# A graph layer's edge stage and dense stage: first indices copied on chip, small loads on a second queue

## The chip, the cores and the metric

The kernel runs on one core of a Trainium2 chip. The core has five engines with an instruction stream each: TensorE (PE, matrix products; weight loads are shown apart as PEld), VectorE (DVE), ScalarE (ACT), GpSimd (POOL) and SyncE (SP). SyncE only issues transfers; ScalarE and GpSimd can issue them too. Transfers run on 16 DMA engines beside all of these. Engines wait for each other and for transfers through semaphores. The metric is the device time of one execution in microseconds (us); smaller is better.

## The reference

One layer of a graph network over 6250 nodes of 256 numbers and 100000 edges, sorted by target node:

```python
xn = _layernorm(x)
x = x + gnn(xn, src, dst) + linear_attention(xn)
x = x + moe(_layernorm(x))

# gnn: q, k, v, skip = four products of xn with 256 x 256 weights (+ bias), 4 heads of 64
alpha = sum(q[dst] * k[src]) / 8
a     = softmax of alpha over the edges of one target node
out   = segment_sum(a * v[src], dst) + skip
h     = _layernorm(xn + out) * ln1_g + ln1_b
gnn   = _layernorm(h + gelu(h @ W1 + b1) @ W2 + b2) * ln2_g + ln2_b

# moe: 8 experts, each token goes to the best 2 of softmax(token @ router)
out   = tokens + sum over e of combine[:, e] * (gelu(tokens @ w1[e] + b1[e]) @ w2[e] + b2[e])
```

## The kernel before

The kernel runs six stages one after the other, with a barrier between any two: constants, `node_phase` (projections of all nodes, key and value rows `kv_rows` and skip rows written to HBM), `step_tables` (the edges cut into steps), `edge_phase`, `dense_phase`, `expert_phase` and `combine_phase`. The change touches the edge stage and the dense stage, and in both only their beginning.

**Edge stage.** The 100000 edges are worked off in 440 steps of 256 edges (two sets of 128, one edge per partition); 8 steps are a chunk, and there are 55 chunks. Five chunks are one trip of the loop (`RING` = 5); the first trip and the last are written out. For each step GpSimd gathers 2 x 128 rows of 516 numbers from `kv_rows` by an indirect DMA (L998); the row numbers stand in `idx`, a ring of five chunks of 128 x 16 integers. The gathered rows go to `kv`, a ring of 20 steps, so GpSimd may run up to 20 steps ahead of the last use of a row. TensorE spreads the query rows to the edges (L1207) by a one-hot matrix `ohT`, which VectorE makes (L1026) from `rb`, the step rows: for each half chunk the target node of every edge, loaded from HBM to all 128 partitions (L979). VectorE multiplies query and key rows (`prod`, L1034) and sums them (`score`, L1040), the softmax follows once per chunk on several engines, ScalarE weights the value rows (L1149), and TensorE and VectorE add them into `slots`, one slot of 125 nodes at a time (L1218, L1055).

The row numbers of all steps lie in SBUF already when the stage begins: `st.src`, 128 x 880 integers, made by the stage before. SyncE copies each chunk's 16 columns of them into `idx` by a DMA from SBUF to SBUF (L975), in its queue ahead of that chunk's two loads of step rows, and each of these waits until the half of `rb` that it overwrites has been used. GpSimd waits for the chunk's index load (`s_idx`, L995) ahead of its first gather. At the stage's beginning ScalarE's queue still holds the rest of the query parts (`slots<-query_parts`, L814), which the stage before has issued.

**Dense stage.** 50 tiles of 125 nodes are taken in 25 groups of two. For each group SyncE loads three tiles of 125 x 512 numbers: skip rows `s1`, attention queries `qm` and the input `xt` (`load`, L1383); each has two buffers. VectorE divides the sums of the edge stage, adds the skip rows and takes mean and variance (`hidden_1`), GpSimd makes the reciprocal root, and VectorE scales and shifts (`hidden_2`, with the rows `ln1_g` and `ln1_b`) to `h`. TensorE turns `h` and `qm` (L1752), multiplies by the mixing matrix (L1788), W1 (L1795) and W2 (L1769), ScalarE applies the gelu between the two with the bias columns `bf1`. VectorE finishes the group in `tokens_1` to `tokens_3`; in its order `hidden_1` of group g+1 stands inside the body of group g, between `tokens_1` and `tokens_2` of group g-1. So `tok` of the first group, which TensorE turns in the body of the second, comes behind `hidden_1` of the third group in VectorE's order.

At the stage's beginning SyncE issues, in this order: the three loads of the first group, six rows of 256 numbers spread to 125 partitions (`ln1_g`, `ln1_b`, `b2`, `ln2_g`, `ln2_b`, `gamma`; 128,000 bytes each), the router's weights `wr`, the columns `bf1` (1024 single numbers), the second group's loads, W1 and W2 (1 MiB each, 128 partitions), and per expert two matrices (256 KiB each, 128 partitions) and two biases spread to 125 partitions. The third group's loads come behind all of these. The eight small loads count up one semaphore, `s_c`; TensorE, ScalarE, GpSimd and VectorE wait for all eight (`16 * NSMALL`) ahead of their work, VectorE only behind its copy of the turned router weights. TensorE waits for W1 and W2 (`s_w`) ahead of its first turn.

Of the kernel before, what the change touches and what calls it, by code (L numbers as in the profile page):

```python
# [27 lines left out]
P = 125  # L28
# [26 lines left out]
SPC = 8  # L55
# [5 lines left out]
T = 2 * SPC  # L61
# [5 lines left out]
RING = 5  # L67
# [9 lines left out]
def ds(start, size):  # L77
    return bass.ds(start, size)


def wait(eng, sem, value):

    if isinstance(value, int) and value <= 0:
        return
    eng.wait_ge(sem, value)  # L85
# [821 lines left out]
def edge_phase(nc, c, st, kv_d):  # L907
# [6 lines left out]
    with ExitStack() as ctx:  # L914
# [56 lines left out]
        @block.sync  # L971
        def _(sp):
            def load_rows(k):
                wait(sp, S["scored"], (k.c - RING + 1) * SPC)
                sp.dma_start(idx[:, k.ring, :], st.src[:, ds(k.c * T, T)]).then_inc(s_idx[k.ring], 16)  # L975
                for u in range(2):

                    wait(sp, S["onehotT"], k.c * SPC - SPC // 2 + u * (SPC // 2))
                    sp.dma_start(rb[:, u, :, :].rearrange("p s e -> p (s e)"),  # L979
                                 st.row_d[ds(k.c * SPC + u * (SPC // 2), SPC // 2), :].rearrange("s e -> (s e)")  # L980
                                 .partition_broadcast(128)).then_inc(s_rb[u], 16)

            chunk_turns(sp, load_rows)
# [22 lines left out]
        def _(dve):  # L1006
            cnt = Count(dve, S["link"])
            for a in (RF0, RF1, RB0, RB1):
                cnt.mark(dve.memset(row[:, a, :], NEG))
# [299 lines left out]
def dense_phase(nc, c, xp, w, s1_d, qm_d):  # L1309
# [6 lines left out]
    with ExitStack() as ctx:  # L1316
# [65 lines left out]
        def _(sp):  # L1382
# [8 lines left out]
            for k, name in enumerate(("ln1_g", "ln1_b", "b2", "ln2_g", "ln2_b")):  # L1391
                sp.dma_start(rows[:, k, :], w["L0_gnn_" + name].partition_broadcast(P)).then_inc(s_c, 16)
            sp.dma_start(rows[:, GAM, :], w["L0_mix_gamma"].partition_broadcast(P)).then_inc(s_c, 16)
            sp.dma_start(wr[:, :], w["L0_ffn_router_w"]).then_inc(s_c, 16)
            with nc.allow_non_contiguous_dma("biases by column, a few KB"):
                sp.dma_start(bf1[:, :], w["L0_gnn_b1"].rearrange("(f p) -> p f", p=128)).then_inc(s_c, 16)
            load(Group(0, 1))
            sp.dma_start(W1[:, :, :], w["L0_gnn_W1"].rearrange("(c p) n -> p c n", p=128)).then_inc(s_w, 16)
            sp.dma_start(W2[:, :, :], w["L0_gnn_W2"].rearrange("(c p) n -> p c n", p=128)).then_inc(s_w, 16)
            for e in range(NE):  # L1400
# [97 lines left out]
        def _(dve):  # L1498
# [198 lines left out]

            dve.wait_ge(S["wrT_psum"], 1)
# [5 lines left out]
            hidden_1(Group(0, 0))  # L1704
# [4 lines left out]
        def _(act):  # L1709
            act.wait_ge(s_c, 16 * NSMALL)  # L1710
# [480 lines left out]
```

## Time and profile before

| | us |
|---|---|
| median of 3 runs | 2601.37 (2599.82 to 2601.8) |
| profiled execution | 2596.55 |
| its span, first to last instruction | 2594.4 |
| VectorE busy | 1986.4 (77% of the span) |
| TensorE busy | 2049.0 (79%) |
| GpSimd busy | 1461.9 (56%) |
| ScalarE busy | 1334.1 (51%) |

The profile is one execution, the table above its busy times. The stages follow each other in the span: the edge stage lies between about 417 and 1675 us, the dense stage begins at 1675.73 with SyncE's first load. Shares over the whole span mix stages with different limits, so the rows below are from stretches of single stages. "<-" behind an idle time names what ended it; "issue" is time in which an engine waited for nothing that the profile shows. A DMA share of 1 is all 16 DMA engines busy; it can read a little over 1.

### The profile page before, as it was taken

To read this page: it belongs to the slowest core of one execution; us is meant where nothing else is said; L and a number is where in the kernel's file an instruction comes from. 1 tells how busy PE (TensorE), PEld (TensorE's weight loads), DVE (VectorE), ACT (ScalarE), POOL (GpSimd) and SP (SyncE) were. 2 spreads that over 40 slices of the span, in tenths; PEclk is the share of its full clock that TensorE was granted. 3 is DMA by queue.
4 is the path that set the end of the run, shared out by engine and by line. 5 is a ranking of instruction groups with operands and counts; after the bars stand their busy time and mean duration, and the time that the engine had idled before them with its cause. 6 is when DMAs were issued, how large, how long until landed. Compare 5 with 4: busy or idle time off the path is not lost. (4 is left out here: it accounts for less than half of the span.)

```text
span 2594.4 us, 54008 instructions
## 1 busy us (share of the span) xinstructions
PE 2049.0 (79%) x10080; PEld 1422.6 (55%) x10081; DVE 1986.4 (77%) x6027; ACT 1334.1 (51%) x4876; POOL 1461.9 (56%) x1664
## 2 busy tenths in 40 slices
PE   7999855788787787877878787659999996588880
PEld 3444433455555555555545555448888885366660
DVE  5777433899999999999999999638888886344446
ACT  2333310577777777777777777714444442122220
POOL 3555203777676676766667677126777777244440
PEclk9999976899999999998899999879999998799995
DMA  4555229887777777777777777252222222233339
GB/s 136 158 156 156 79 60 211 234 230 224 208 223 208 208 225 208 222 207 214 217 209 222 211 222 225 62 169 64 70 70 71 62 79 54 75 98 92 100 85 299
DMA packets 229810, 410.08 MB, mean 158 GB/s; under 512 B 55496, under 2 KB 139948, under 8 KB 229600
## 3 DMA queue, kind: packets, MB, share of 16 engines
q0 software_dynamic: 97024, 259.51, 35.7%
q1 hardware_dynamic: 109402, 121.42, 15.5%
q10 hardware_dynamic: 23174, 27.16, 4.0%
q14 instruction: 178, 1.46, 0.2%
q8 instruction: 32, 0.52, 0.1%
HBM read 336.59 MB, written 70.71 MB: 157 GB/s over the span
## 5 line engine op out<-in xcount | busy, mean ns | idle before, releaser
L998 POOL DMA_INDIRECT e_kv<-kv_rows,e_idx x880 | 837.7, 952 | 378.2 <-issue 193.4
L1149 ACT ACTIVATE e_wv<-e_kv,e_ex 128x65 f32<-128x65 f32 x3520 | 864.0, 337 | 22.5 <-issue 22.5
L1218 PE MATMUL e_pa<-e_wv,e_oh 128*125 128x260 f32 x1760 | 517.0, 419 | 42.2 <-DVE slots L1055 28.2
L1207 PE MATMUL e_pq<-slots,e_ohT 125*128 x2640 | 409.6, 292 | 72.4 <-DVE e_ohT L1026 53.9
L1207 PEld LDWEIGHTS e_pq<-slots,e_ohT 125*128 125x128 bf16 x2640 | 245.2, 102 | 258.6 <-issue 193.4
L1218 PEld LDWEIGHTS e_pa<-e_wv,e_oh 128*125 128x125 f32 x1760 | 315.1, 200 | 118.5 <-ACT e_wv L1149 65.2
L1034 DVE TENSOR_TENSOR e_prod<-e_pq,e_kv 128x512 f32<-128x512 f32 x440 | 297.5, 676 | 24.6 <-DMA e_kv<-kv_rows,e_idx 20.6
L1040 DVE TENSOR_REDUCE e_score<-e_prod 128x8 f32<-128x512 f32 x440 | 298.5, 678 | 4.4 <-issue 3.3
L1915 POOL DMA_INDIRECT expert_rows<-m_y,m_dest x108 | 127.5, 1180 | 188.8 <-DVE m_y L1997 181.9
L1055 DVE SCALAR_TENSOR_TENSOR slots<-slots,e_keep,e_pa 125x260 f32 x440 | 209.4, 476 | 14.2 <-PE e_pa L1218 8.3
L1769 PE MATMUL d_pffn<-d_W,d_fT 128*125 128x256 f32 x800 | 186.6, 382 | 0.0
L1018 DVE TENSOR_TENSOR e_oh<-iota,e_row 128x250 f32<-128x250 f32 x440 | 178.2, 405 | 3.0 <-issue 2.2
L1795 PE MATMUL d_ph<-d_hT,d_W 128*128 128x250 f32 x800 | 173.1, 374 | 0.0
L1769 PEld LDWEIGHTS d_pffn<-d_W,d_fT 128*125 128x125 f32 x800 | 147.2, 189 | 20.1
L1795 PEld LDWEIGHTS d_ph<-d_hT,d_W 128*128 128x128 f32 x800 | 142.4, 189 | 27.0
L1450 POOL DMA_INDIRECT token_rows<-d_tok,d_idx x100 | 126.5, 1265 | 28.9 <-issue 25.7
L1026 DVE TENSOR_SCALAR e_ohT<-e_rb,lane 125x256 bf16<-125x256 bf16 x440 | 134.3, 306 | 9.8 <-DMA e_rb<-step_rows 9.8
L1725 ACT ACTIVATE d_fT<-d_ph,d_bf 128x250 f32<-128x250 f32 x200 | 93.8, 469 | 89.4 <-PE d_ph L1795 89.4
L1984 DVE TENSOR_TENSOR m_hid<-m_pu,x_be 125x256 f32<-125x256 f32 x108 | 45.9, 425 | 109.4 <-PE m_pt L2053 44.0
L2031 ACT ACTIVATE m_hid<-m_hid 125x256 f32<-125x256 f32 x108 | 45.0, 417 | 164.3 <-DVE m_hid L1984 164.3
L2062 PE MATMUL m_pu<-x_We,m_tkT 128*125 x432 | 118.5, 397 | 0.5 <-issue 0.5
L1170 ACT ACTIVATE e_seg<-e_seg 68x128 f32<-68x128 f32 x55 | 17.0, 309 | 184.9 <-DVE e_seg L1093 184.9
(289 smaller groups left out, 3429.6 us busy)
## 6 DMA issues: line engine op xcount, KB each, us to landing
e_rb<-step_rows SPq DMA_DIRECT2D x110, 256.0 KB
e_kv<-kv_rows,e_idx POOLq DMA_INDIRECT x880, 3.8
m_tk<-token_rows SPq DMA_DIRECT2D x108, 126.0 KB
kv_rows<-n_kv SPq DMA_DIRECT2D x50, 225.8 KB
f_ya<-expert_rows SPq DMA_DIRECT2D x25, 448.0 KB
query_parts<-n_qp ACTq DMA_DIRECT2D x50, 168.0 KB
slots<-query_parts ACTq DMA_DIRECT2D x5, 1680.0 KB
n_xt<-in_x_dram SPq DMA_DIRECT2D x25, 250.0 KB
```

The lines of the kernel that those rows point to most:

```text
L998: pool.indirect_dma_start(out=kv[:, r, j, :], out_offset=None, in_=kv_d[:, :], in_offset=bass.IndirectOffsetOnAxis(ap=idx[:, k.ring, 2 * s ...
L1018: dve.tensor_tensor(oh[:, s % OR, :, :], c.iota[0:EP, 0:P].unsqueeze(1).broadcast_to([EP, 2, P]), st.row[:, ds((k.c * SPC + s) * 2, 2)].un ...
L1026: dve.tensor_scalar(ohT[:, s % OR, :, :], rb[0:P, s // (SPC // 2), s % (SPC // 2), :].rearrange("p (j e) -> p j e", j=2), c.lane[0:P, 0:1] ...
L1034: dve.tensor_tensor(prod[:, :, :], pq[s % 2][0:EP, :].rearrange("p (j d) -> p j d", j=2), kv[:, k.place(s, KVR), :, 0:D], ALU.mult).then_i ...
L1040: dve.tensor_reduce(score[:, k.ring, :, 2 * s:2 * s + 2].rearrange("p h j -> p j h"), prod[:, :, :].rearrange("p j (h d) -> p j h d", h=H) ...
L1055: dve.scalar_tensor_tensor(slot, slot, st.keep[:, ds(q, 1)], pa[s % 2][0:P, 0:SLOT], ALU.mult, ALU.add).then_inc(S["added"], 1)
L1149: m = act.activation(w4[:, j, h, :], kv[:, k.place(s, KVR), j, D + h * VH:D + (h + 1) * VH], ACT.Copy, scale=ex[:, k.ring, h, 2 * s + j:2 ...
L1207: m = pe.matmul(pq[s % 2][0:EP, j * D:(j + 1) * D], ohT[:, s % OR, j, :], c.slots[:, ds(n + 1, 1), part * D // 2:(part + 1) * D // 2] .rea ...
L1218: m = pe.matmul(pa[s % 2][0:P, 0:SLOT], oh[:, s % OR, j, :], wv[:, k.place(s, WR), j, :], start=j == 0, stop=j == 1)
L1769: x = pe.matmul(pffn[0:P, t * D:(t + 1) * D], fT[:, f, t * P:(t + 1) * P], W2[:, f, :], start=f == 0, stop=f == NF - 1)
L1795: x = pe.matmul(ph[f % 2][:, 0:2 * P], W1[:, cc, f * 128:(f + 1) * 128], hT[:, cc, :], start=cc == 0, stop=cc == KC - 1)
L1915: pool.indirect_dma_start(out=xp.y_d[:, :], out_offset=bass.IndirectOffsetOnAxis(ap=dest[:, t.place(TU):t.place(TU) + 1], axis=0), in_=y[: ...
```

## The change

In the edge stage the index columns of the first five chunks (the first trip of the loop) are no longer loaded by SyncE. VectorE copies them at the start of its stream, one instruction per chunk, and each copy adds the same 16 to the chunk's semaphore that the load did. From the sixth chunk on the load stands where it stood.

In the dense stage five of the eight small loads (`ln1_g`, `ln1_b`, `b2`, `wr`, `bf1`) are issued by ScalarE at the start of its stream; `ln2_g`, `ln2_b` and `gamma` stay on SyncE. The second group's three loads move behind W1 and W2. VectorE runs `hidden_1` of the first group ahead of its copy of the router's weights and of its wait for the small loads.

```diff
         def _(sp):
             def load_rows(k):
-                wait(sp, S["scored"], (k.c - RING + 1) * SPC)
-                sp.dma_start(idx[:, k.ring, :], st.src[:, ds(k.c * T, T)]).then_inc(s_idx[k.ring], 16)
+                if not isinstance(k.c, int) or k.c >= RING:
+                    sp.wait_ge(S["scored"], (k.c - RING + 1) * SPC)
+                    sp.dma_start(idx[:, k.ring, :], st.src[:, ds(k.c * T, T)]).then_inc(s_idx[k.ring], 16)
                 for u in range(2):
...
         def _(dve):
             cnt = Count(dve, S["link"])
+            for r in range(RING):
+                dve.tensor_copy(idx[:, r, :], st.src[:, r * T:(r + 1) * T]).then_inc(s_idx[r], 16)
             for a in (RF0, RF1, RB0, RB1):
...
             load(Group(0, 0))
-            for k, name in enumerate(("ln1_g", "ln1_b", "b2", "ln2_g", "ln2_b")):
+            for k, name in ((LG2, "ln2_g"), (LB2, "ln2_b")):
                 sp.dma_start(rows[:, k, :], w["L0_gnn_" + name].partition_broadcast(P)).then_inc(s_c, 16)
             sp.dma_start(rows[:, GAM, :], w["L0_mix_gamma"].partition_broadcast(P)).then_inc(s_c, 16)
-            sp.dma_start(wr[:, :], w["L0_ffn_router_w"]).then_inc(s_c, 16)
-            with nc.allow_non_contiguous_dma("biases by column, a few KB"):
-                sp.dma_start(bf1[:, :], w["L0_gnn_b1"].rearrange("(f p) -> p f", p=128)).then_inc(s_c, 16)
-            load(Group(0, 1))
             sp.dma_start(W1[:, :, :], w["L0_gnn_W1"].rearrange("(c p) n -> p c n", p=128)).then_inc(s_w, 16)
             sp.dma_start(W2[:, :, :], w["L0_gnn_W2"].rearrange("(c p) n -> p c n", p=128)).then_inc(s_w, 16)
+            load(Group(0, 1))
...
+            hidden_1(Group(0, 0))
             dve.wait_ge(S["wrT_psum"], 1)
...
             dve.wait_ge(s_c, 16 * NSMALL)
-            hidden_1(Group(0, 0))
             hidden_2(Group(0, 0))
...
         def _(act):
+            for k, name in ((LG1, "ln1_g"), (LB1, "ln1_b"), (FB2, "b2")):
+                act.dma_start(rows[:, k, :], w["L0_gnn_" + name].partition_broadcast(P)).then_inc(s_c, 16)
+            act.dma_start(wr[:, :], w["L0_ffn_router_w"]).then_inc(s_c, 16)
+            with nc.allow_non_contiguous_dma("biases by column, a few KB"):
+                act.dma_start(bf1[:, :], w["L0_gnn_b1"].rearrange("(f p) -> p f", p=128)).then_inc(s_c, 16)
             act.wait_ge(s_c, 16 * NSMALL)
```

SyncE's queue at the start of the edge stage, before (x2 counts equal rows in a row; `step_rows` at L805 is the last transfer of the stage before):

```order
L805 DMA step_rows<-t_rowq 110x4x256
L742 UNCONDITIONAL_BRANCH
L971 UNCONDITIONAL_BRANCH
L975 DMA e_idx<-e_src 128x16
L979 DMA e_rb<-step_rows 128x1024 x2
```

Here an index load stands ahead of each chunk's two loads of step rows. The same queue and place with the change:

```order
L971 UNCONDITIONAL_BRANCH
L980 DMA e_rb<-step_rows 128x1024 x10
L716 UNCONDITIONAL_BRANCH
L716 ISA
L976 ISA
L976 DMA e_idx<-e_src 128x16
```

The first load of step rows stands first now, and the first index load comes with the loop, for the sixth chunk.

VectorE's stream at the same place, with the change (before, the memsets stood first):

```order
L1006 UNCONDITIONAL_BRANCH
L1010 COPY e_idx<-e_src 128x16 x5
L1012 MEMSET e_rows 1x70 x4
L1013 MEMSET e_score 128x20
L1015 TENSOR_SCALAR e_upto<-iota,lane 128x128 x2
L1029 TENSOR_SCALAR e_ohT<-e_rb,lane 125x256 x3
```

The five copies stand ahead of everything that VectorE does in the stage.

SyncE's queue at the start of the dense stage, before (`d_s` is the skip rows, `d_W` is W1 and W2, `d_bf` the bias columns; of the rows named `ln_g` and `ln_b` the first are ln1's, the second ln2's):

```order
L1387 DMA d_xt<-in_x_dram 125x2x256
L1392 DMA d_rows<-in_L_gnn_ln_g_dram 125x256
L1392 DMA d_rows<-in_L_gnn_ln_b_dram 125x256
L1392 DMA d_rows<-in_L_gnn_b_dram 125x256
L1392 DMA d_rows<-in_L_gnn_ln_g_dram 125x256
L1392 DMA d_rows<-in_L_gnn_ln_b_dram 125x256
L1393 DMA d_rows<-in_L_mix_gamma_dram 125x256
L1394 DMA d_wr<-in_L_ffn_router_w_dram 8x256
L1396 DMA d_bf<-in_L_gnn_b_dram 128x8x1
L1387 DMA d_s<-skip_rows 125x2x256
L1387 DMA d_qm<-mixq_rows 125x2x256
L1387 DMA d_xt<-in_x_dram 125x2x256
```

W1 comes behind the last of these. The same queue and place with the change:

```order
L1390 DMA d_xt<-in_x_dram 125x2x256
L1395 DMA d_rows<-in_L_gnn_ln_g_dram 125x256
L1395 DMA d_rows<-in_L_gnn_ln_b_dram 125x256
L1396 DMA d_rows<-in_L_mix_gamma_dram 125x256
L1397 DMA d_W<-in_L_gnn_W_dram 128x2x1024
L1398 DMA d_W<-in_L_gnn_W_dram 128x8x256
L1390 DMA d_s<-skip_rows 125x2x256
L1390 DMA d_qm<-mixq_rows 125x2x256
L1390 DMA d_xt<-in_x_dram 125x2x256
L1401 DMA x_We<-in_L_ffn_w_dram 128x2x256
```

Before, eleven loads stand between the first group's and W1; now three do, and the second group's stand behind W2.

## Rows read from the trace of the kernel before

**Rows 1.** Timeline, start of the edge stage: start us, us, engine, line, operation [idle before].

```profile
417.33 0.60 SPq L975 DMA_DIRECT2D e_idx<-e_src  x1
...
417.41 0.12 DVE L1009 MEMSET e_rows<- 1x70 f32 x1 [1.42 <-PEq L2167]
...
428.24 1.20 POOL L998 DMA_INDIRECT e_kv<-kv_rows,e_idx  x1 [10.80 <-DMA e_idx<-e_src]
428.30 0.68 DVE L1026 TENSOR_SCALAR e_ohT<-e_rb,lane 125x256 bf16<-125x256 bf16 x3 [9.78 <-DMA e_rb<-step_rows]
...
432.24 0.95 POOL L998 DMA_INDIRECT e_kv<-kv_rows,e_idx  x1 [0.30 <-issue]
...
436.13 0.69 DVE L1034 TENSOR_TENSOR e_prod<-e_pq,e_kv 128x512 f32<-128x512 f32 x1 [7.15 <-DMA e_kv<-kv_rows,e_idx]
...
467.25 0.94 POOL L998 DMA_INDIRECT e_kv<-kv_rows,e_idx  x1 [0.30 <-issue]
...
472.46 0.69 DVE L1034 TENSOR_TENSOR e_prod<-e_pq,e_kv 128x512 f32<-128x512 f32 x1 [2.17 <-DMA e_kv<-kv_rows,e_idx]
```

**Rows 2.** Waits, 412 to 482 us: engine and line, waited for: us, times, longest.

```profile
DVE e_prod L1034 <- DMA e_kv<-kv_rows,e_idx: 19.1, 7, 7.1
```

**Rows 3.** Windows, edge stage in its rhythm: busy (instructions) of PE, PEld, DVE, ACT, POOL.

```profile
482.00:1640.00 1158.00, 920.34 (x5080) 617.57 (x5079) 1092.92 (x2886) 880.12 (x3775) 796.81 (x837) 0.94 0.76 216
```

**Rows 4.** Waits of VectorE, 482 to 1640 us.

```profile
DVE e_prod L1034 <- DMA e_kv<-kv_rows,e_idx: 1.5, 1, 1.5
```

**Rows 5.** Windows: the last three columns are granted clock, DMA share, GB/s.

```profile
418.00:428.00 10.00, 0.00 (x0) 0.00 (x0) 0.52 (x5) 0.00 (x0) 0.00 (x0) 0.50 0.80 159
460.00:480.00 20.00, 11.95 (x64) 8.23 (x65) 14.98 (x38) 7.60 (x34) 15.13 (x17) 0.74 0.83 245
1678.00:1692.00 14.00, 0.00 (x0) 0.00 (x0) 0.00 (x0) 0.00 (x0) 0.00 (x0) 0.50 0.37 109
1694.00:1702.00 8.00, 0.00 (x0) 0.00 (x0) 6.53 (x16) 0.00 (x0) 2.18 (x3) 0.50 1.06 269
```

**Rows 6.** Timeline, start of the dense stage.

```profile
1675.73 0.29 SPq L1387 DMA_DIRECT2D d_s<-skip_rows  x1
...
1677.06 2.10 SPq L1392 DMA_DIRECT2D d_rows<-in_L_gnn_ln_g_dram  x1
...
1686.75 2.36 SPq L1387 DMA_DIRECT2D d_s<-skip_rows  x1
...
1692.33 0.38 PE L1743 MATMUL d_pl<-ident,d_wr 8*128 8x8 f32 x2 [17.57 <-DMA d_bf<-in_L_gnn_b_dram]
1692.75 0.17 DVE L1699 COPY d_wrT<-d_pl 128x16 f32<-128x16 f32 x1 [17.29 <-PE d_pl L1743]
...
1698.80 0.69 DVE L1543 TENSOR_TENSOR d_h<-d_h,d_rows 125x512 f32<-125x512 f32 x1
...
1705.84 0.69 DVE L1543 TENSOR_TENSOR d_h<-d_h,d_rows 125x512 f32<-125x512 f32 x1
...
1707.07 1.10 PE L1752 MATMUL d_pT<-ident,d_qm 125*128 125x125 f32 x4 [14.36 <-DMA d_W<-in_L_gnn_W_dram]
...
1723.68 0.59 PE L1752 MATMUL d_pT<-ident,d_h 125*128 125x125 f32 x4
...
1739.03 0.69 DVE L1532 TENSOR_TENSOR d_rh<-d_rh,d_s 125x512 f32<-125x512 f32 x1 [10.14 <-DMA d_s<-skip_rows]
...
1746.54 1.09 PE L1752 MATMUL d_pT<-ident,d_tok 125*128 125x125 f32 x4 [8.60 <-DVE d_tok L1514]
```

**Rows 7.** DMA queues, 12 to 20 us (q1 SyncE's, q10 ScalarE's): packets, MB, share.

```profile
q1 hardware_dynamic: 443, 0.58, 19.8%
q10 hardware_dynamic: 392, 0.39, 13.8%
```

**Rows 8.** DMA queues, 420 to 422 us.

```profile
q10 hardware_dynamic: 278, 0.41, 90.1%
q1 hardware_dynamic: 46, 0.09, 14.5%
```

## The prediction

> **What bounds the kernel now.** I read the page's busy shares and its chain of waits first. The chain covers only the last stage, where finished rows are summed and stored, and the change touches nothing there; so I went to the two places the diff touches and read the timeline of each: the start of the edge stage and the start of the dense stage.
>
> Start of the edge stage [rows 1]. SyncE issues the first index load at 417.33 us; GpSimd's first gather starts at 428.24, after 10.80 us of waiting for that load. VectorE has waited 9.78 us by then too: its first one-hot table starts at 428.30, when the first step rows have landed. From 428.24 the gathers follow each other every 1.25 us (the fourth starts at 432.24, the thirty-second at 467.25: 28 gathers in 35.01 us). VectorE's first product needs the first four gathers and starts at 436.13; up to 472.46 it waits for gathered rows seven times, 19.1 us in total [rows 2], so this start-up is paced by the gathers. After it they are no bound: from 482 to 1640 us VectorE is busy 1092.92 of 1158 us [rows 3] and waits for gathered rows once, for 1.5 us [rows 4]. A stage that is bound by VectorE for 1158 us carries a start-up shift to its end unchanged.
>
> Start of the dense stage [rows 6]. Everything waits for loads: TensorE for the small rows until 1692.33, then for W1 and W2 until 1707.07, 14.36 us; VectorE then for the skip rows of the third group of nodes until 1739.03, 10.14 us; and TensorE, after one more chain on VectorE, until 1746.54, 8.60 us. Of the waits the third group's ends last, and the steady rhythm starts from it.
>
> **The edge part.** Five loads of 8 KB leave SyncE's queue and five VectorE copies take their place, in front of its memsets. A copy of 128 x 16 elements took 0.17 us (from PSUM, the nearest row [rows 6]); VectorE enters the stage at 417.41, so the first indices are ready at about 417.58. With the 0.3 us that GpSimd spends ahead of each gather (1.25 us spacing less 0.95 us duration) the first gather starts at 417.9 instead of 428.24: 10.4 us earlier. The five copies, under 1 us together, lie in VectorE's wait for the step rows, which lasts until 428.30. Were that cover gone they would cost that 1 us. Bounds of the gather start: 417.7 (copy at no cost) and 418.6 (all five copies ahead of it), so a shift of 9.6 to 10.5 us.
>
> Whether the data keep pace is the open cost. Between 418 and 428 us the transfer engines still move 159 GB/s [rows 5], 1.59 MB: the last query parts and the first step rows. The early gathers now share with these. To serve the thirty-second gather at its new time (467.25 less 10.4 = 456.9, rows on VectorE 5.2 us later as before, 462.1) they must move those 1.59 MB, 32 gathers of 128 x 516 x 4 bytes (8.45 MB) and four further step-row loads of 0.26 MB (1.05 MB): 11.1 MB from 418 us. At 269 GB/s, what a filled stretch moved at a share of 1.06 [rows 5], that takes 41.2 us, to 459.2, and with the 2.9 us that lay between the end of the fourth gather (432.24 + 0.95) and its use at 436.13 it is there at 462.1: just in time. At the 245 GB/s that 460 to 480 moved at a share of only 0.83 it would be 45.3 us, a use at 466.2, and a shift of 6.3 us; scaled to a share of 1.06, those 245 are 313 GB/s, and there is slack. I take the full 10.4 us, since the row with 245 was limited by GpSimd's rhythm and not by the transfers; the ends are 6.3 and 10.5.
>
> Is VectorE then late instead? Its path from 436.13 to 472.46 is 36.3 us, of which 12.0 are waits for gathers after the first (19.1 less 7.1), so 24.3 us of its own. From a first product as late as 436.13 it would still be at that point at 460.4, ahead of 462.1. The gathers stay the bound, and the shift is theirs.
>
> **The dense part.** Three row loads, the router's and the bias columns' move from SyncE's queue to ScalarE's, and the second group's three loads go behind W1 and W2. What decides is which resource these loads wait in. A load whose tile has 125 rows uses about a third of the transfer engines: while only such loads run, 1678 to 1692, the share is 0.37 and the rate 109 GB/s, while with W1, W2 and the first expert's matrices in flight, 128 rows each, it is 1.06 and 269 GB/s [rows 5]. And a second queue does not add a second third: between 12 and 20 us both queues carry traffic, almost all of it 125-row loads, and their shares, 19.8% and 13.8%, sum to 33.6% [rows 7]. Where a fully busy set reads 1.06, 0.336 is 0.32 of 16 engines, that is five, and 125 is 5 x 25. The Trainium skill (DMA: Bandwidth & Descriptors, sections "Why a DMA increments its semaphore by 16 and not by 1" and "Issuing engines are not separate DMA queues") speaks against this part of the change: such a load is spread over the largest k up to 16 that divides its dims, always the lowest-numbered k, and a second issuing queue adds no engines; 125 gives k = 5, and by that rule the move to ScalarE's queue is worth 0, where two independent queues would make it rival A's 6.1 us. The trace agrees, with 33.6% for both queues together.
>
> So I count what five engines move ahead of the third group's skip rows: first group 0.77 MB, six rows 0.77, second group 0.77, 5/16 of W1 and W2 0.66, 5/16 of the expert matrices 1.31, the expert biases 2.05, the skip rows 0.26, together 6.6 MB. At 109 GB/s that is 60 us; the trace has 63.3 (1675.73 to 1739.03 [rows 6]). The change reorders this list and takes nothing off it: the third group lands as late after the stage's start as before. Gain at the point that counts: 0. In detail: W1 and W2 no longer stand behind the second group's 0.77 MB and land 0.77 / 109 = 7.0 us earlier, at 1700.1 in the old stage's time; h of the first group, ready at 1699.49 even at the old pace, is not later than that; TensorE starts 7 us earlier; and VectorE's wait for the third group grows from 10.1 to about 17 us, TensorE's from 8.6 to about 15.6. The second group's rows land later, by the 0.66 MB of W1 and W2 on the five engines, 6 us: its h, ready at 1706.53 before, is then ready at 1712.5, and TensorE turns it at 1723.68 less 7, 1716.7, so 4 us cover the move; without them the cost would be hidden in the longer wait for the third group all the same. Moving hidden_1 of the first group up gains nothing at that point for the same reason. Bounds: a gap of 1 us on the five engines (a loss of 1), or the whole 7.0 us.
>
> **Sum.** Edge -10.4, dense 0. Against the profiled execution, 2596.55 us (span 2594.4 and 2.15 around it), that is 2586.15. The median of the runs, 2601.37, lies 4.82 us above that execution, so I forecast 2591.0.
>
> **Rivals.**
> A: the dense gain survives. If SyncE's queue and not the five engines set the pace, the third group comes earlier by what leaves that queue: eight small loads took 9.69 us to issue (1677.06 to 1686.75 [rows 6]), five of them 6.1 us. For it: the issues do take about a microsecond each. Against: the 33.6% for two queues, and the 60 us that the five engines' bytes explain. 2591.0 - 6.1 = 2584.9.
> B: the early gathers bring little. If they get nothing before 428 us and 245 GB/s after, 9.5 MB take 38.8 us, a use at 469.7, a shift of 2.8: 2598.6. For it: between 420 and 422 the queue that came second, SyncE's, had 14.5% of the engines while ScalarE's, already filled, had 90.1% [rows 8]. Against: the share of 0.83 leaves room.
> C, the other side: the gathers starve the step rows. At 211 GB/s (0.264 MB each 1.25 us) of the 245 they leave 34 GB/s, and the 1.59 MB take 47 us, until 465. VectorE starts its first product no earlier than that, and with 24.3 us of its own passes the point of 472.46 at 489.3: 16.8 us later than before, 2618. It decides once the first product is later than 448.2 (472.46 less 24.3). Against: a filled queue kept its share against a newcomer [rows 8]. The Trainium skill (DMA: Bandwidth & Descriptors, section on queues, rings and completion order) says that each engine takes its queues in turn, packet by packet; by that rule the step rows would get at least a third and C could not happen; the trace shows turns of 90.1 to 14.5, not even ones, so I leave C a small chance.
>
> **How the numbers follow.** Forecast 0.67, A 0.13, B 0.15, C 0.05. A measurement here can tell about 0.2%, 5.2 us, from no change. Faster: forecast, A, and a little of B, 0.82. Same: the rest of B, 0.13. Slower: C, 0.05. The forecast's own range is a shift of 6.3 to 10.5 and about 1 us of run-to-run spread: 2590 to 2596. To hold 8 in 10 with A and part of B: 2583.5 to 2598.0.
>
> **What would show it.** Right: no wait of GpSimd for indices, first gather at about 417.9; fewer than seven waits for gathered rows only if they were queued; the thirty-second gather at about 457 and the product behind it at about 462; the edge stage's end and the dense stage's first load 10.4 us earlier. In the dense stage, counted from its first load: TensorE's wait for W1 and W2 over 24 us after it instead of 31.3, VectorE at the third group's rows still 63 us after it, with a wait near 17 us. Wrong: the third group 57 us after the start (A), a first product later than 436 with the thirty-second gather's rows near 470 (B), or step rows after 445 (C).

## The result, and the profile after

The changed kernel took 2589.3 us (median of 7 runs, 2585.91 to 2590.8), the kernel before, measured again beside it, 2598.11 us (7 runs, 2594.75 to 2601.8). The ratio is 0.9961, 95% interval 0.995 to 0.9973: faster by 7 to 13 us. The profiled execution took 2590.09 us with a span of 2588.0, against 2596.55 and 2594.4.

The start of the edge stage, timeline of the changed kernel (answers to [rows 1]):

```profile
417.21 0.17 DVE L1010 COPY e_idx<-e_src 128x16 int32<-128x16 int32 x1 [1.38 <-PEq L2172]
417.64 0.41 DVE L1010 COPY e_idx<-e_src 128x16 int32<-128x16 int32 x4 [0.26 <-issue]
...
426.83 0.68 DVE L1029 TENSOR_SCALAR e_ohT<-e_rb,lane 125x256 bf16<-125x256 bf16 x3 [8.07 <-DMA e_rb<-step_rows]
430.18 0.69 DVE L1037 TENSOR_TENSOR e_prod<-e_pq,e_kv 128x512 f32<-128x512 f32 x1 [2.68 <-DMA e_kv<-kv_rows,e_idx]
...
462.50 0.69 DVE L1037 TENSOR_TENSOR e_prod<-e_pq,e_kv 128x512 f32<-128x512 f32 x1 [2.35 <-DMA e_kv<-kv_rows,e_idx]
```

GpSimd in the same stretch, the first and the thirty-second gather:

```profile
418.38 1.29 POOL L999 DMA_INDIRECT e_kv<-kv_rows,e_idx  x1 [1.10 <-DVE e_idx L1010]
...
457.56 0.98 POOL L999 DMA_INDIRECT e_kv<-kv_rows,e_idx  x1 [0.30 <-issue]
```

A copy takes 0.17 us; the first gather starts 1.00 us behind the first copy's end, 9.86 us earlier than in [rows 1]. The gathers keep their rhythm, the thirty-second comes at 457.56 (467.25 before), and the product that waits for its rows at 462.50. The step rows are not starved: VectorE has them at 426.83, its first product at 430.18. Waits of the stretch 405 to 482 us (against the 19.1 us of [rows 2]; columns: us, times, longest):

```profile
DVE e_prod L1037 <- DMA e_kv<-kv_rows,e_idx: 12.5, 7, 2.7
```

The start of the dense stage, timelines of SyncE's queue, VectorE and TensorE (answers to [rows 6]):

```profile
1660.89 0.29 SPq L1390 DMA_DIRECT2D d_s<-skip_rows  x1
...
1662.23 4.98 SPq L1395 DMA_DIRECT2D d_rows<-in_L_gnn_ln_g_dram  x1
...
1673.53 6.43 SPq L1390 DMA_DIRECT2D d_s<-skip_rows  x1
...
1686.38 1.09 PE L1757 MATMUL d_pT<-ident,d_qm 125*128 125x125 f32 x4 [5.03 <-DMA d_W<-in_L_gnn_W_dram]
...
1727.32 0.69 DVE L1532 TENSOR_TENSOR d_rh<-d_rh,d_s 125x512 f32<-125x512 f32 x1 [18.64 <-DMA d_s<-skip_rows]
...
1734.83 1.10 PE L1757 MATMUL d_pT<-ident,d_tok 125*128 125x125 f32 x4 [17.09 <-DVE d_tok L1514]
```

Call S the stage's first load. S is at 1660.89, 14.84 us earlier than in [rows 6]: 5 us more than the first gather. W1 and W2 end TensorE's wait at S+25.5 (S+31.3 before). But the third group's skip rows end VectorE's at S+66.4 (S+63.3 before), and its wait is 18.64 us instead of 10.14. So the trace shows two things beside the expected shift: something more was gained inside the edge stage, and the third group came 3.1 us later in the dense one. The experiments look for both.

The extra gain lies where one trip of the edge loop ends and the next begins. VectorE then idles for several us with no wait that the profile shows. Waits of VectorE for "issue", 482 to 1640 us, the kernel before and the changed one:

```profile
DVE e_fix L1106 <- issue: 28.2, 8, 3.9
```

```profile
DVE e_fix L1109 <- issue: 23.6, 8, 3.3
```

Eight such places, 4.6 us less in all. A DMA queue of its own is busy in the one looked at here: queues of the kernel before from 666 to 671 us, round the stall of 3.84 us that ends at 670.37:

```profile
q0 software_dynamic: 213, 0.68, 46.4%
q14 instruction: 4, 0.03, 1.9%
```

The queue named "instruction" carries, by its name, code. The Trainium skill (Runtime: NRT & Kernel Launch, section "Instruction fetch mechanics") states that a taken branch whose target lies outside what the engine holds of its code makes it fetch the target's page before it goes on; the stall at the loop's return, with 4 packets on that queue, agrees. The row doesn't tell which engine's code these packets are, so that VectorE waits for its own is argued and not shown.

### The profile page after: what moved, and what is told of

It is laid out like the page before. It is cut to its first block and busy times, and to the rows that moved or that the text cites. A ratio compares the mean times of both kernels' runs of the same rounds, so it can differ in the third digit from the quotient of the medians.

```text
span 2588.0 us, 54009 instructions
## 1 busy us (share of the span) xinstructions
PE 2051.9 (79%) x10080; PEld 1425.4 (55%) x10081; DVE 1985.7 (77%) x6032; ACT 1334.2 (52%) x4876; POOL 1461.3 (56%) x1664
## 5 line engine op out<-in xcount | busy, mean ns | idle before, releaser
L1037 DVE TENSOR_TENSOR e_prod<-e_pq,e_kv 128x512 f32<-128x512 f32 x440 | 297.4, 676 | 20.2 <-DMA e_kv<-kv_rows,e_idx 12.5
L1450 POOL DMA_INDIRECT token_rows<-d_tok,d_idx x100 | 126.8, 1268 | 28.9 <-issue 25.7
L2067 PE MATMUL m_py<-x_We,m_hidT 128*125 x432 | 113.7, 386 | 0.0
```

What stands on the lines that cost most here:

```text
L1037: dve.tensor_tensor(prod[:, :, :], pq[s % 2][0:EP, :].rearrange("p (j d) -> p j d", j=2), kv[:, k.place(s, KVR), :, 0:D], ALU.mult).then_i ...
L2067: x = pe.matmul(out, lhsT[:, cc, :], weights[:, ds(e, 1), cc, :].rearrange("p a d -> p (a d)"), start=cc == 0, stop=cc == KC - 1)
```

## The experiments

Differences below are of medians, against the kernel before on the same chip; in brackets the 95% interval of the ratio. My theory: the first gathers' start carries through the edge stage; the dense part is worth about nothing, since both queues' 125-row loads use the same five DMA engines. Rivals: part of the gain comes from the dense stage (SyncE's issues set the pace); or from something beside the gathers.

**The edge part alone**, with the dense stage as before:

```diff
-                wait(sp, S["scored"], (k.c - RING + 1) * SPC)
-                sp.dma_start(idx[:, k.ring, :], st.src[:, ds(k.c * T, T)]).then_inc(s_idx[k.ring], 16)
+                if not isinstance(k.c, int) or k.c >= RING:
+                    sp.wait_ge(S["scored"], (k.c - RING + 1) * SPC)
+                    sp.dma_start(idx[:, k.ring, :], st.src[:, ds(k.c * T, T)]).then_inc(s_idx[k.ring], 16)
...
+            for r in range(RING):
+                dve.tensor_copy(idx[:, r, :], st.src[:, r * T:(r + 1) * T]).then_inc(s_idx[r], 16)
```

> Only the edge part of the change (five index copies by VectorE); the dense stage is loaded as before. Theory (the gathers start 10 us earlier and the stage, bound by VectorE, carries that through; the dense part is worth nothing or a loss of up to 3 us): first gather at 418.4 us, first product at about 430, 32nd gather at about 457.6, and the whole kernel 9 to 13 us faster than before, at least as fast as the changed kernel. The third group's rows then stand 63.3 us after the dense stage's first load, as before. The changed kernel's trace also showed 4.6 us more gained at the boundaries of the loop's trips: if that belongs to the edge part, the dense stage starts 14 to 15 us earlier here too; if it is spread from run to run, about 10. Rival (a good part of the gain comes from the dense stage): 3 to 6 us faster only.

2585.49 us, 11.7 faster [0.9941, 0.9965]; first gather at 417.50, S at 1660.16, third group at S+63.0. By medians the edge part is worth more than the whole change, though the intervals, 9 to 15 and 7 to 13 us, overlap.

**The dense part alone**: of the changed kernel, the edge part taken back.

```diff
-                if not isinstance(k.c, int) or k.c >= RING:
-                    sp.wait_ge(S["scored"], (k.c - RING + 1) * SPC)
-                    sp.dma_start(idx[:, k.ring, :], st.src[:, ds(k.c * T, T)]).then_inc(s_idx[k.ring], 16)
+                wait(sp, S["scored"], (k.c - RING + 1) * SPC)
+                sp.dma_start(idx[:, k.ring, :], st.src[:, ds(k.c * T, T)]).then_inc(s_idx[k.ring], 16)
...
-            for r in range(RING):
-                dve.tensor_copy(idx[:, r, :], st.src[:, r * T:(r + 1) * T]).then_inc(s_idx[r], 16)
```

> Only the dense part (five small loads on ScalarE's queue, W1 and W2 ahead of the second group); the edge stage starts as before. Theory (five engines serve the 125-row loads of both queues, so reordering is worth nothing at the third group): within 3 us of before, the third group's rows 63 to 66.5 us after the stage's first load, W1 and W2 at 24 to 26 us. The 3.1 us that the changed kernel's third group came later is the price of the slow first 7 us with two queues, and shows here again: 0 to 3 us slower than before. Rival A (SyncE's issues set the pace): 5 to 6 us faster, third group at 57 us. On the loop's trips: this edge loop is the one of before, so the intervals across a boundary of trips read 25.4 to 26.0 us if the changed kernel's shorter ones (24.9 to 25.4) come with its edge code, and anything between if they are spread.

2600.24 us, 3.0 slower [1.0, 1.0019]. Its S is at 1671.73 and the third group at S+66.2:

```profile
1737.89 0.69 DVE L1529 TENSOR_TENSOR d_rh<-d_rh,d_s 125x512 f32<-125x512 f32 x1 [19.39 <-DMA d_s<-skip_rows]
```

So the late third group is the dense part's own and comes back in another kernel. The 3.0 us are less sure: their interval runs from 0 to 4.9 us. By medians -11.7 and +3.0 make -8.7, the whole measured -8.8. Rival A (5 to 6 us of gain) is out. At the trips of its edge loop, which is that of before, VectorE waited 27.8 us: the shorter stalls go with the edge code.

**One queue.** The changed kernel, the five small loads back on SyncE's queue:

```diff
+            for k, name in ((LG1, "ln1_g"), (LB1, "ln1_b"), (FB2, "b2")):
+                sp.dma_start(rows[:, k, :], w["L0_gnn_" + name].partition_broadcast(P)).then_inc(s_c, 16)
+            sp.dma_start(wr[:, :], w["L0_ffn_router_w"]).then_inc(s_c, 16)
...
             sp.dma_start(W1[:, :, :], w["L0_gnn_W1"].rearrange("(c p) n -> p c n", p=128)).then_inc(s_w, 16)
...
         def _(act):
-            for k, name in ((LG1, "ln1_g"), (LB1, "ln1_b"), (FB2, "b2")):
...
```

> The changed kernel with its five small loads back on SyncE's queue, ahead of W1 and W2, so that ScalarE's queue loads nothing at the dense stage's start; the order of W1, W2 and the second group stays as changed. Theory (both queues share five engines, a second queue gives nothing): the same time as the changed kernel within 3 us, third group 63 to 66 us after the stage's first load. If the 3.1 us later arrival is the price of two queues at once, third group at 63 us and 2 to 3 us faster than the changed kernel; if it is the price of the new order of W1 and W2, at 66 us again. Rival A (issue time on one queue counts): five issues of 1.2 us come back, W1 and W2 and the third group 6 us later than in the changed kernel.

2588.37 us, 8.8 faster than before [0.995, 0.9976], as the changed kernel. W1 and W2 at S+23.6, the third group at S+63.8 (S is 1661.01):

```profile
1724.83 0.69 DVE L1537 TENSOR_TENSOR d_rh<-d_rh,d_s 125x512 f32<-125x512 f32 x1 [18.02 <-DMA d_s<-skip_rows]
```

The five issues on SyncE's queue delay nothing; in the trace the second queue costs 2.6 us at the third group, which the runs' times can't tell from nothing. Queues of the changed kernel and of this one, from 1661 to 1669 us, the first 8 us of the stage:

```profile
DMA packets 1366, 0.65 MB, mean 82 GB/s; under 512 B 732, under 2 KB 1366, under 8 KB 1366
...
q10 hardware_dynamic: 988, 0.27, 16.0%
q1 hardware_dynamic: 378, 0.38, 14.3%
```

```profile
DMA packets 696, 0.70 MB, mean 88 GB/s; under 512 B 10, under 2 KB 696, under 8 KB 696
...
q1 hardware_dynamic: 696, 0.70, 28.8%
```

With two queues 732 small packets, nearly all from `bf1` (4 bytes each), stand among the large ones of the first loads, while SyncE's fourth issue takes 4.98 us instead of 2.30. The 0.05 MB less of these 8 us make half a us at 109 GB/s (an estimate), not 2.6. The Trainium skill (DMA: Bandwidth & Descriptors, section "Issuing engines are not separate DMA queues") says that issuing from several engines saves only the time of the issue; here the engines' share is 30.3% on two queues and 28.8% on one, which agrees.

**Only the first chunk's copy**; SyncE loads the columns of chunks 2 to 5 as before.

```diff
-                if not isinstance(k.c, int) or k.c >= RING:
+                if not isinstance(k.c, int) or k.c >= 1:
...
-            for r in range(RING):
+            for r in range(1):
```

> The changed kernel, but only the first chunk's index columns are copied by VectorE; the other four chunks' come from SyncE's loads as before. Theory (what counts is that the first chunk's 16 gathers can start): first gather at 418.4 us and the same time as the changed kernel within 2 us, since the second chunk's gathers come up 16 x 1.25 = 20 us later, at 438, when its load of some 11 us has landed. Rival (the gain needs all five copies, or comes from SyncE's queue being free for step rows): the first step rows come 1.5 us later again at 428.3, or a gap of up to 10 us opens between the 16th and the 17th gather, and the gain falls to 0 to 6 us.

2589.92 us, 7.3 faster [0.996, 0.9982], within 2 us of the changed kernel; first gather at 417.39, first step rows at 425.10, eight waits for gathered rows, 12.7 us, against the changed kernel's seven and 12.5. The first chunk's indices are what the start needs. From the dense part alone this kernel differs only by that one copy in place of the first load, and is 10.3 us faster by medians. The stalls at the loop's trips, though, are nearly those of before:

```profile
DVE e_fix L1109 <- issue: 25.3, 8, 3.7
```

**The copies without their use.** The kernel before with five copies of the same shape at the same place, into a tile that nothing reads:

```diff
...
+            for r in range(RING):
+                dve.tensor_copy(pad[:, r, :], st.src[:, r * T:(r + 1) * T])
```

> The kernel before, with five VectorE copies of the same shape into a tile that nothing reads, at the place where the changed kernel has its own; indices still come by SyncE's loads. Eight boundaries of loop trips took 205.6 and 205.2 us in the two kernels without the copies and 200.6 to 202.7 in the four with them. If the copies' place in VectorE's code is what shortens them: 200.6 to 202.7 here, the dense stage's first load 3 to 5 us earlier than in the kernel before by that alone, and the kernel 3 to 5 us faster. If the earlier gathers or the missing loads on SyncE's queue shorten them: 205 again, and the same time as before within 2 us.

2594.65 us, 2.9 faster (0.8 to 5.2) [0.998, 0.9997], with the first gather still at 424.93:

```profile
DVE e_fix L1109 <- issue: 21.7, 8, 3.0
```

Five instructions that do nothing useful ahead of VectorE's loop make the kernel faster, so some 3 us of the change's gain have nothing to do with the indices. They lie at the trips' ends, as the profiles together show (next experiment); this row alone wouldn't, since the profiled run, 2585.35 us, is the fastest of twelve. That the loop's new place in VectorE's code is what shortens the stalls is the likeliest reading, but no run shows it. (The expectations count the time from one chunk to the next across the eight ends of a trip: 205.6 us before, 201.1 in the changed kernel, 199.1 here.)

**The kernel before once more**, for a second profile.

> The kernel before once more, for a second profile of it. The first gather started at 428.24 us in its first profile, 424.32 and 424.93 in two kernels with the same index loads. If the first profile was a late one: 424 to 426 here, so that the gain of the copies is 7 us in a usual run and not 10. The eight boundaries of loop trips 205 to 206 us again; the third group at S+63.

2598.8 us. First gather and stalls (the eight trip ends take 203.1 us, less than the 205 expected):

```profile
425.27 1.20 POOL L998 DMA_INDIRECT e_kv<-kv_rows,e_idx  x1 [8.22 <-DMA e_idx<-e_src]
```

```profile
DVE e_fix L1106 <- issue: 25.7, 8, 3.5
```

Four profiles with index loads had the first gather at 428.24, 424.32, 424.93 and 425.27: the one from which I predicted was the latest. With copies it lies between 416.89 and 418.48 in ten profiles. The usual gain there is 7 us and not 10. The stall's total spreads too, 28.2 and 25.7 us in the same kernel: 25.3 to 28.2 in the four profiles with one copy or none, 21.7 to 24.9 in the ten with five. From the first gather to S it took 1245.0 to 1247.5 us in those four and 1239.8 to 1244.3 in those ten, so the gain of the five copies stands above the spread, but not far.

The dense stage of this profile (S is 1670.28) also tells what the late third group is worth. VectorE's start on the fourth group in the first profile of the kernel before, in this one and in the changed kernel:

```profile
1757.44 0.69 DVE L1532 TENSOR_TENSOR d_rh<-d_rh,d_s 125x512 f32<-125x512 f32 x1
```

```profile
1755.44 0.69 DVE L1532 TENSOR_TENSOR d_rh<-d_rh,d_s 125x512 f32<-125x512 f32 x1
```

```profile
1745.17 0.69 DVE L1532 TENSOR_TENSOR d_rh<-d_rh,d_s 125x512 f32<-125x512 f32 x1
```

That is S+81.7, S+85.2 and S+84.3, where the third group came at S+63.3, S+64.3 and S+66.4. The two profiles of one kernel differ more than the change does. TensorE's clock goes with it: after its wait (8.60, 8.13 and 17.09 us) TensorE starts again at a granted clock of 0.50, which is 1.2 of 2.4 GHz, and from S+75 to S+80 the clock was 0.97, 0.50 and 0.77 (third column from the end):

```profile
1750.73:1755.73 5.00, 5.00 (x32) 4.50 (x32) 2.52 (x8) 3.28 (x5) 3.77 (x4) 0.97 0.04 2
```

```profile
1745.28:1750.28 5.00, 5.00 (x22) 4.62 (x21) 1.34 (x4) 0.97 (x2) 4.71 (x6) 0.50 0.00 0
```

```profile
1735.89:1740.89 5.00, 5.00 (x28) 4.35 (x27) 3.11 (x11) 1.35 (x3) 3.86 (x5) 0.77 0.02 3
```

The fourth group stands at S+81.7 to 85.2 in the four profiles with the dense stage of before and at S+83.8 to 84.3 in the three with the changed one. So a loss of 3 us at the third group isn't seen beyond it.

**Third group ahead of the expert weights.**

```diff
             load(Group(0, 1))
+            load(Group(0, 2))
             for e in range(NE):
...
-                if g.within(0, NGR - 2):
+                if g.within(1, NGR - 2):
                     load(g.plus(2))
```

> The changed kernel with the third group's three loads issued right behind the second group's, ahead of the expert weights, instead of behind them. Theory (the start of the dense stage ends with the third group's skip rows, and these wait behind 6.6 MB on five engines, of which the expert matrices and biases are 3.4 MB): 3.2 MB stand ahead of them now, 30 us at 109 GB/s and 3 us for the slow start, so they are there at S+33 (S: the stage's first load), ahead of the S+47.8 at which VectorE comes to them (66.4 less its wait of 18.6). The wait of 18.6 us goes; the fourth group's skip rows are then the next that wait behind the expert loads, at about S+70, where VectorE comes at S+64, so some 6 us come back: 10 to 18 us faster than the changed kernel. Rival (another resource sets the pace, SyncE's issues or all 16 engines): the third group still at S+55 or later, and less than 8 us.

2583.83 us, 13.7 faster than before [0.9928, 0.9955], so 5 faster than the changed kernel where 10 to 18 were expected. The third group's wait is gone, and the fourth's took its place:

```profile
1709.20 0.69 DVE L1533 TENSOR_TENSOR d_rh<-d_rh,d_s 125x512 f32<-125x512 f32 x1
...
1739.74 0.69 DVE L1533 TENSOR_TENSOR d_rh<-d_rh,d_s 125x512 f32<-125x512 f32 x1 [12.97 <-DMA d_s<-skip_rows]
```

It waits 13 us and not 6, and SyncE's queue shows why: the third group's `xt` needs the first group's buffer, and while the queue stood there the expert loads behind it didn't start.

```profile
1687.80 1.99 SPq L1390 DMA_DIRECT2D d_qm<-mixq_rows  x1
1699.95 0.26 SPq L1390 DMA_DIRECT2D d_xt<-in_x_dram  x1
1700.25 0.45 SPq L1402 DMA_DIRECT2D x_We<-in_L_ffn_w_dram  x1
```

From 1690 to 1699 us the transfer engines were at a share of 0.24 (last three columns: clock, share, GB/s):

```profile
1690.00:1699.00 9.00, 9.00 (x42) 7.57 (x41) 4.63 (x16) 4.25 (x9) 4.63 (x7) 0.94 0.24 79
```

**128 partitions instead of 125** for the small rows and the expert biases:

```diff
...
-        rows = sb("rows", [P, 6, D])
+        rows = sb("rows", [128, 6, D])
...
-                    sp.dma_start(xp.be[:, k, e, :], w["L0_ffn_" + name][e, :].partition_broadcast(P)).then_inc(xp.loaded, 16)
+                    sp.dma_start(xp.be[:, k, e, :], w["L0_ffn_" + name][e, :].partition_broadcast(128)).then_inc(xp.loaded, 16)
...
```

> The changed kernel with the six small rows and the sixteen expert bias rows broadcast to 128 partitions instead of 125 (three rows more, which nothing reads); order and queues as changed. Theory (125 rows use five of 16 engines, 128 rows all): what five engines carry ahead of the third group's skip rows falls from 6.6 to about 4.7 MB, 43 us and 3 for the slow start, so these are there at S+46 instead of S+66.4, just as VectorE comes to them; share of the engines near 1.0 instead of 0.34 while the biases load; 10 to 18 us faster than the changed kernel. Rival (the low share is the descriptors' size or the queue's own, not the row count): bytes grow by 2%, third group at S+66 to 68, no gain.

2572.96 us, 24.6 faster than before [0.9889, 0.9918], 16 faster than the changed kernel, for 2.4% more bytes in these loads. The third group comes at S+50.7 (S is 1659.70):

```profile
1710.43 0.69 DVE L1532 TENSOR_TENSOR d_rh<-d_rh,d_s 125x512 f32<-125x512 f32 x1 [7.34 <-DMA d_s<-skip_rows]
```

That is 15.7 us earlier, where 1.9 MB (11/16 of the 0.77 MB of small rows and the 2.05 MB of biases) taken off the five engines at 109 GB/s make 18. SyncE's queue while it issues only expert matrices and biases, in the changed kernel from 1690 to 1710 us and here from 1680 to 1700:

```profile
q1 hardware_dynamic: 4037, 3.92, 66.1%
```

```profile
q1 hardware_dynamic: 5479, 5.23, 88.6%
```

The rival (the share is low for the packets' size or the queue's sake) is out: the queue is the same and so is the packets' mean size (0.97 and 0.95 KB), only the rows' count differs. By the rule of the Trainium skill named in the prediction (DMA: Bandwidth & Descriptors, section "Why a DMA increments its semaphore by 16 and not by 1") 128 partitions go to 16 engines and 125 to five; the trace agrees, with 88.6% against 66.1%.

**`wr` and `bf1` on SyncE's queue, three row loads on ScalarE's.**

```diff
+            sp.dma_start(wr[:, :], w["L0_ffn_router_w"]).then_inc(s_c, 16)
+            with nc.allow_non_contiguous_dma("biases by column, a few KB"):
+                sp.dma_start(bf1[:, :], w["L0_gnn_b1"].rearrange("(f p) -> p f", p=128)).then_inc(s_c, 16)
             sp.dma_start(W1[:, :, :], w["L0_gnn_W1"].rearrange("(c p) n -> p c n", p=128)).then_inc(s_w, 16)
...
         def _(act):
-            act.dma_start(wr[:, :], w["L0_ffn_router_w"]).then_inc(s_c, 16)
...
```

> The changed kernel with the router's weights and the bias columns (elements of 4 bytes) back on SyncE's queue ahead of W1 and W2; the three row loads stay on ScalarE's queue. With one queue (all five on SyncE's) the third group came at S+63.8, with two at S+66.0 to 66.4. If the 4-byte elements on the second queue are what costs (they slow the first 8 us): S+63.3 to 64.3 here. If two queues at once cost it, whatever they carry: S+65.5 to 66.5. In time: 0 to 3 us faster than the changed kernel.

2585.42 us, 12.1 faster than before [0.9941, 0.9967], 3 faster than the changed kernel by medians, with overlapping intervals; third group at S+65.1, between the 63.8 of one queue and the 66.0 to 66.4 of two. Its first 8 us, from 1660.26 to 1668.26:

```profile
DMA packets 632, 0.63 MB, mean 79 GB/s; under 512 B 12, under 2 KB 632, under 8 KB 632
```

With hardly a small packet they run at 79 GB/s, as slowly as the 80 of the changed kernel in the 8 us from its own S (88 with one queue), and SyncE's fourth issue takes 4.88 us. So the slow first 8 us and the long issue go with the second queue and not with small packets. What makes up the rest of the 2.6 us stays open.

**Width, on one queue and in the old order.** The one-queue kernel, and the edge part alone, each with the diff of the 128 partitions:

> 128 partitions and one queue: the changed kernel with its five small loads back on SyncE's queue ahead of W1 and W2, and all broadcasts 128 partitions wide; the third group's loads behind the expert weights as changed. The second queue cost 2.2 to 2.6 us at the third group where the rows were 125 wide. If that price stays: third group at S+48 to 49 instead of S+50.7, 2 us faster than with 128 partitions on two queues. If it comes from the narrow rows alone: no difference within 2 us.

> The edge part and the 128-partition broadcasts, with the dense stage's loads in the order and on the queue of the kernel before (W1 and W2 behind the second group). Theory (with the five engines relieved, the third group comes at S+48 to 51 in either order, and W1 and W2 are then what TensorE waits for): the new order of W1 and W2 may now be worth something, up to the 5 us by which they come earlier in it; 0 to 5 us slower than 128 partitions in the new order, and 10 us or more faster than the edge part alone. Rival (the width gains only together with the new order): no faster than the edge part alone.

One queue: 2572.88 us, 24.2 faster than before [0.9893, 0.9921], third group at S+47.9 against S+50.7 on two queues, the same time within what can be told; so the second queue's price at the third group, 2.8 us, doesn't come from the narrow small rows. Old order: 2570.69 us, 26.3 faster [0.9885, 0.9915], with TensorE's wait for W1 and W2 until S+27.3 (S+18.7 in the new order on one queue) and no wait for the third group. So the new order of W1, W2 and the second group gains nothing, whether the rows are wide or narrow: the old one, in this kernel and in the edge part alone, is 2.2 and 2.9 us faster by medians than the new one on one queue, with overlapping intervals. That `hidden_1` of the first group runs earlier is part of both new-order kernels and was not tried alone.

**All together**: the edge part and the diffs of one queue, of 128 partitions and of the third group ahead of the expert weights.

> All that the runs so far point to: the edge part; W1 and W2 ahead of the second group; every small load on SyncE's queue; broadcasts to 128 partitions; the third group's loads ahead of the expert weights. With 128 partitions alone (on two queues) VectorE still waited 7.34 us for the third group and came to it at S+43.4 by itself; with the third group first alone that wait went and the fourth group's wait of 12.97 us came. Here the third group should be there by S+32 and the fourth by S+58, where VectorE needs it at about S+58: both waits at most 2 us each, 7 to 9 us faster than with 128 partitions alone, 2564 to 2567 us. If the fourth group's rows wait again (all 16 engines full until then): 3 us faster only.

2564.51 us, 32.5 faster than before [0.9863, 0.9896], some 24 faster than the changed kernel. No wait for the third group, 1.49 us for the fourth:

```profile
1702.86 0.69 DVE L1538 TENSOR_TENSOR d_rh<-d_rh,d_s 125x512 f32<-125x512 f32 x1
...
1721.91 0.69 DVE L1538 TENSOR_TENSOR d_rh<-d_rh,d_s 125x512 f32<-125x512 f32 x1 [1.49 <-DMA d_s<-skip_rows]
```

## Why the prediction came out as it did

The difference forecast was 10.4 us, the one measured 8.8 by medians. The 2589.3 us lie inside 2583.5 to 2598.0 and 0.7 below the forecast's own 2590 to 2596; the kernel before, measured again, was 3.3 us faster than the 2601.37 from which the forecast started. One term of the difference was too large and another was missing, with errors of opposite sign, so that the sum came out near is luck in part.

- *First gather at 417.9, the gathers' rhythm kept, the product at 462.1.* Measured 418.38 and 462.50 (from the copy's end to the gather it was 1.00 us and not 0.3); the first product well ahead of 436. The choice of the full shift over the 6.3 us of the lower end held for the profiled pair. B (the early gathers get nothing) and C (the step rows starve) did not happen: 12.5 us of waits instead of 19.1, step rows at 426.83.
- *The shift is 10.4 us.* The step that took 428.24 from one profile as the usual start was mis-sized: three further profiles put it at 424.3 to 425.3, so the term is about 7 us. The wait for that one transfer was 10.80 us in the first profile and 7.30 to 8.22 in the others, and I had treated it as fixed.
- *"A stage that is bound by VectorE carries a start-up shift to its end unchanged."* Missed: S moved by 14.84 us in the profiled pair where the first gather moved by 9.86. The 28.2 us in which VectorE waits at the loop's trips for nothing that the profile shows stood in the profile of before, and I didn't ask whether five more instructions ahead of the loop would move them. With copies that nothing uses the kernel got 2.9 us faster (0.8 to 5.2).
- *Dense stage 0: the third group as late as before.* At the third group the step missed by 2 to 3 us. The list of bytes was borne out: widening the rows took 15.7 us off the third group where the bytes make 18. But "the change reorders this list and takes nothing off it" left out that a second queue costs something, of which the slower first 8 us are half a us. The bound "a gap of 1 us" was too narrow; three kernels with all five loads on ScalarE's queue showed S+66.0 to 66.4, five with one queue and narrow rows S+63.0 to 64.3. At the fourth group the loss is no longer seen above the spread, so for the kernel's time 0 stayed near.
- *W1 and W2 over 24 us after S, VectorE's wait near 17, TensorE's near 15.6.* Measured 25.5, 18.64 and 17.09: the earlier weights turned into a longer wait for the third group, as worked out, and the latter two carry the late third group.
- *A: SyncE's issues set the pace.* Out: with all issues back on SyncE's queue the third group came earlier, not later.

So 7 us of gathers and some 3 us at the trips' ends, less 0 to 3 us in the dense stage: near the forecast, but by another sum. The edge part alone, at 11.7 us (interval 9 to 15), is in line with the first two. The split is no finer than that: the intervals of the two small terms run from 0.8 to 5.2 and from 0 to 4.9 us. What stays open is why the second queue slows the start, why five more instructions shorten the stalls, and why the stall differs by 2.5 us in eight trips between two profiles of the same kernel.

## What to carry to other kernels

Before moving a load to another queue, ask how many DMA engines it uses: loads of 125 rows kept a third of the engines busy here (a share of 0.34 to 0.37), on one queue or two, and three rows that nobody reads were worth 16 us, more than the whole change. When a wait goes, read who waits next in the same queue; the fourth group took over from the third, and the expert loads stood behind a buffer that wasn't free. And take a start that depends on a transfer from more than one profile, and measure a small gain beside a kernel that has the edit's instructions without their use: here that alone was worth 2.9 us.

## What was not expected of the hardware

- VectorE stalled at the loop's return for 21.7 to 28.2 us over eight trips, 3.0 to 3.9 us at the longest; five added copies of 0.17 us or less took 2.9 us (0.8 to 5.2) off the kernel.
- A transfer of 8 KB from SBUF to SBUF, at the same place, let the gathers start between 424.32 and 428.24 us in four profiles of three kernels, 425.27 and 428.24 in the same one.
- SyncE's fourth issue of the dense stage took 4.98 us while ScalarE's queue loaded too (4.88 without the small packets), 2.10 us in [rows 6] and 2.30 with one queue in the new order.
